# Stencil from a table, first two images by halves, four image buffers with all grays formed earlier, small loads on another queue

### Which function is being tuned?

```python
gray = jnp.einsum('bchw,c->bhw', x, w)[:, None]          # x: (8, 3, 256, 256)
edges = jax.lax.conv_general_dilated(gray, scharr, window_strides=(1, 1), padding='SAME', ...)
edge = jnp.sqrt(jnp.square(edges)).sum(axis=1) / 2
h = edge
K = jnp.einsum('mn,mln->ml', C_re, jnp.exp(at))          # kernel of the long convolution
y = irfft(rfft(u) * rfft(K))                             # u = h, length doubled
h = _layernorm(h + y + u * D)
h = _layernorm(h + ffn(h))                               # router, top 2 of 8 experts, one shared expert
```

### Which lines change?

The stencil comes ready from the host as a table and DVE no longer builds it from bands and taps; ScalarE and DVE still split it into high and low part. The first two images are loaded, turned gray and multiplied by halves, first halves first. There are four image buffers instead of three, the grays of images 4 to 7 are formed earlier in the orders of ScalarE and DVE, and the loads of images 6 and 7 stand ahead of the seam rows of pair 1. Small loads move from ScalarE's queue to SyncE's; the table with the identity goes the other way.

```diff
-        NX = 3
+        NX = 4
@@ sync
-            sp.dma_start(small[:, 0:EARLY], A["small_table"][:, 0:EARLY]).then_inc(s_const, 16)
-            for b in range(NX):
-                load_image(b)
+            for lh in range(LH):
+                for b in range(2):
+                    sp.dma_start(image[:, b, :, lh], x[b, :, lh * P:(lh + 1) * P, :].rearrange("c p m -> p c m")
+                                 ).then_inc(s_image[b] if lh else s_half[b], 16)
+            load_image(2)
             load_image(3)
+            sp.dma_start(small[:, EARLY:], A["small_table"][:, EARLY:]).then_inc(s_late, 16)
+            sp.dma_start(d_row[:], A["D"].rearrange("(a m) -> a m", a=1)).then_inc(s_late, 16)
+            sp.dma_start(dft[:].rearrange("p a b -> p (a b)"), A["dft_table"]).then_inc(s_late, 16)
+            seam_rows(0)
             load_image(4)
-            seam_rows(0)
+            load_image(5)
+            sp.dma_start(wr1[:], ...)
+            ...
             sp.wait_ge(s_kq, MP // KCH)
             for i in range(P // Q):
                 sp.dma_start(taps_k[Q * i:Q * i + Q, :, :], kq[:, i::P // Q, :]).then_inc(s_relay, 16)
-            load_image(5)
-            seam_rows(1)
             load_image(6)
             load_image(7)
+            seam_rows(1)
             seam_rows(2)
@@ scalar
             act.dma_start(params[:], A["params"]).then_inc(s_param, 16)
-            act.dma_start(small[:, EARLY:], ...)
-            ...
+            act.dma_start(stencil_in, A["stencil_table"]).then_inc(s_stencil_in, 16)
+            act.dma_start(small[:, 0:EARLY], A["small_table"][:, 0:EARLY]).then_inc(s_const, 16)
...
-            powers(far_at, range(8), Q)
-            gray_first(0)
-            powers(far_at, range(8, NB), Q).then_inc(s_far, 1)
-            gray_first(1)
-            act.wait_ge(s_st0, 5)
-            act.activation(stencil[:, 0], stencil_parts[:, 0], ACT.Copy).then_inc(s_sth, 1)
-            gray_hi(0)
-            gray_hi(1)
+            gray_first(0, 0)
+            act.wait_ge(s_stencil_in, 16)
+            act.activation(stencil[:, 0].rearrange("p f x l -> p (f x l)"), stencil_in, ACT.Copy).then_inc(s_sth, 1)
+            gray_first(1, 0)
+            powers(far_at, range(4), Q)
+            gray_hi(0, 0)
+            gray_hi(1, 0)
+            gray_first(0, 1)
+            gray_first(1, 1)
+            powers(far_at, range(4, NB), Q).then_inc(s_far, 1)
+            gray_hi(0, 1)
+            gray_hi(1, 1)
             powers(decay_at, range(Q), 1).then_inc(s_decay, 1)
...
             gray_hi(2)
             gray_hi(3)
+            gray_first(4)
+            gray_first(5)
             abs_edges(1)
-            gray_first(4)
+            gray_first(6)
+            gray_first(7)
             abs_edges(2)
-            gray_first(5)
             gray_hi(4)
             gray_hi(5)
...
             abs_edges(3)
-            act.dma_start(wr1[:], ...)
-            ...
-            gray_first(6)
-            gray_first(7)
             gray_hi(6)
             gray_hi(7)
             abs_edges(4)
@@ tensor
-            pe.wait_ge(s_stencil, 1)
             pe.wait_ge(s_pad, 2)
-            edges_inside(0)
+            first_edges()
@@ vector
-            for dy in range(3):
-                dve.tensor_tensor(stencil_parts[:, dy], BAND[dy]...)
-            for dy in (1, 2):
-                ...
-            gray_rest(0)
-            gray_rest(1)
+            gray_rest(0, 0)
+            gray_rest(1, 0)
             dve.wait_ge(s_sth, 1)
...
-            gray_lo(0)
-            gray_lo(1)
+            gray_lo(0, 0)
+            gray_lo(1, 0)
+            gray_rest(0, 1)
+            gray_rest(1, 1)
+            (the decay product c_decay, moved up from behind the seam's stencil)
+            gray_lo(0, 1)
+            gray_lo(1, 1)
...
             gray_rest(4)
+            gray_rest(5)
...
-            gray_rest(5)
+            gray_rest(6)
+            gray_rest(7)
             gray_lo(4)
             gray_lo(5)
             dve.wait_ge(s_kfc, 4)
             products(0)
-            gray_rest(6)
-            gray_rest(7)
             gray_lo(6)
             gray_lo(7)
```

More of the change, by code:

```diff
@@ L51 @@
 assert 2 * FULL + HALF == SLOT_TILES and HALF > E and FIRST < SHARED
-EARLY = 7 * P + 2
+EARLY = 4 * P + 2
 SMALL = EARLY + 2 * P + E * E + 1 + SLOT_TILES
-PARAMS = (("log_dt", MP), ("A_log", 1), ("taps", 18), ("seam_taps", 2), ("C_re", 2 * N_STATE))
+PARAMS = (("log_dt", MP), ("A_log", 1), ("seam_taps", 2), ("C_re", 2 * N_STATE))
 SOFT, GAP = 4, 21
@@ L71, in shape_constants @@
     row, col = pos, freq
-    bands = [(row - col == dy - 1) for dy in range(3)]
     ramp = np.broadcast_to(col, (P, P))
@@ L78, in shape_constants @@
     upto = np.broadcast_to((np.arange(E)[None, :] <= np.arange(E)[:, None]).reshape(1, -1), (P, E * E))
-    small = np.concatenate([np.stack(bands + [row == col, ramp], 1).reshape(P, -1), seam.reshape(P, -1),
+    small = np.concatenate([np.stack([row == col, ramp], 1).reshape(P, -1), seam.reshape(P, -1),
                             1 - is_lo, is_lo, row < col, np.ones((P, P)), upto, pos,
@@ L96, in front @@
     small, eps_t, bank, wr1, br1 = keep["small"], keep["eps"], keep["bank"], keep["wr1"], keep["br1"]
[L97 to L100, removed]
+    IDENT = small[:, 0:P]
+    SEAM = [small[0:18, (2 + i) * P:(3 + i) * P] for i in range(2)]
     IS_HI, IS_LO = small[0:18, EARLY - 2:EARLY - 1], small[0:18, EARLY - 1:EARLY]
@@ L120, in front @@
             at += n
-        taps = param["taps"].rearrange("p (f y x) -> p f y x", f=2, y=3)
         seam_taps = param["seam_taps"][0:18]
@@ L145, in front @@
         shift = sb("shift0", [P, TILES])
-        stencil_parts = prod[:].rearrange("p a b c w -> p (a b c w)")[:, 0:18 * P].rearrange(
-            "p (y f x l) -> p y f x l", y=3, f=2, x=3)
+        stencil_in = prod[:].rearrange("p a b c w -> p (a b c w)")[:, 0:6 * P]
         decay = scratch[:].rearrange("p (q m) -> p q m", q=Q)
@@ L155, in front @@
         s_image = [sem(f"s_image{i}") for i in range(NX)]
+        s_half = [sem(f"s_half{i}") for i in range(2)]
+        s_stencil_in = sem("s_stencil_in")
         s_const, s_param, s_late = sem("s_const"), sem("s_param"), sem("s_late")
@@ L163, in front @@
         s_rows = [sem(f"s_rows{i}") for i in range(PAIRS)]
-        s_st0, s_stencil = sem("s_st0"), sem("s_stencil")
+        s_stencil = sem("s_stencil")
         s_edge = sem("s_edge")
@@ L189, in front, with part_of, grays @@
         KCH = 512 // (2 * NB)
+        PARTS = [(0, 0), (1, 0), (0, 1), (1, 1)] + [(b, None) for b in range(2, B)]
+        def part_of(b, lh):
+            return PARTS.index((b, lh)), slice(0, LH) if lh is None else lh
+        def grays(b):
+            return b + 3
         block = ctx.enter_context(nc.Block())
@@ L197, in load_image @@
                 if b >= NX:
-                    sp.wait_ge(s_glo, b - NX + 1)
+                    sp.wait_ge(s_glo, grays(b - NX))
                 sp.dma_start(image[:, b % NX], x[b].rearrange("c (q p) m -> p (c q) m", p=P)
@@ L204, in seam_rows @@
                 sp.wait_ge(s_pad, 2)
-                sp.wait_ge(s_glo, 2 * g + 2)
+                sp.wait_ge(s_glo, grays(2 * g + 1))
                 if g >= 2:
@@ L216, in seam_rows @@
                         sp.dma_start(to, windows).then_inc(s_rows[g], 16)
-            sp.dma_start(small[:, 0:EARLY], A["small_table"][:, 0:EARLY]).then_inc(s_const, 16)
-            for b in range(NX):
-                load_image(b)
+            for lh in range(LH):
[3 more added lines that the diff above has]
+            load_image(2)
             load_image(3)
+            sp.dma_start(small[:, EARLY:], A["small_table"][:, EARLY:]).then_inc(s_late, 16)
+            sp.dma_start(d_row[:], A["D"].rearrange("(a m) -> a m", a=1)).then_inc(s_late, 16)
+            sp.dma_start(dft[:].rearrange("p a b -> p (a b)"), A["dft_table"]).then_inc(s_late, 16)
+            seam_rows(0)
             load_image(4)
-            seam_rows(0)
+            load_image(5)
+            sp.dma_start(wr1[:], A["Wr1"].rearrange("(c p) r -> p c r", p=P)).then_inc(s_early, 16)
+            sp.dma_start(br1[:], A["br1"].rearrange("(r a) -> r a", a=1)).then_inc(s_early, 16)
+            sp.dma_start(keep["wr2"][:], A["Wr2"]).then_inc(s_early, 16)
+            sp.dma_start(keep["br2"][:], A["br2"].partition_broadcast(P)).then_inc(s_early, 16)
+            sp.dma_start(keep["b1_in"][:], A["b1"].rearrange("e (a p) -> (e a) p", p=P)).then_inc(s_early, 16)
+            sp.dma_start(keep["b2_rows"][:].rearrange("p e m -> p (e m)"),
+                         A["b2"].rearrange("e m -> (e m)").partition_broadcast(P)).then_inc(s_early, 16)
             sp.wait_ge(s_kq, MP // KCH)
@@ L262, in sum_products @@
                     if g == 1 and k == 0:
-                        pool.wait_ge(s_glo, B)
+                        pool.wait_ge(s_glo, grays(5))
                     if g >= 2 and k == 0:
@@ L291, in _, with gray_first, gray_hi @@
```

(91 more changed lines are left out.)

### What does the profiler show before the change?

The page is one execution under the profiler, slowest core; times in us unless marked ns, Lnnn a source line. Parts: engine busy times, 40 slices in busy tenths (PEclk is TensorE's granted clock), DMA queues, the critical chain, the costliest instruction groups (busy, mean ns, idle before and its releaser), DMA issues.

```text
span 499.6 us, 9059 instructions
## 1 busy us (share of the span) xinstructions
PE 446.4 (89%) x3430; PEld 405.4 (81%) x3430; DVE 365.6 (73%) x475; ACT 313.7 (63%) x574; POOL 260.4 (52%) x171
## 2 busy tenths in 40 slices
PE   0789979988699979999999999999999999999970
PEld 0676646434599979999999999999999999999970
DVE  5815897541689963678976878887886998685895
ACT  6574224333775507868886886878676787688532
POOL 3012778860064555428866785869676787351000
PEclk9999999987699989999999999999999999999995
DMA  8415711111000064666877685777587677501904
GB/s 283 131 22 143 274 55 42 37 49 42 1 1 1 1 247 142 239 217 220 284 223 293 205 280 191 247 295 258 195 265 276 212 251 264 190 33 46 313 1 168
DMA packets 28033, 82.89 MB, mean 166 GB/s; under 512 B 3461, under 2 KB 18382, under 8 KB 21206
## 3 DMA queue, kind: packets, MB, share of 16 engines
q1 hardware_dynamic: 23008, 70.08, 42.0%
q0 software_dynamic: 3744, 10.23, 5.3%
q10 hardware_dynamic: 1238, 2.01, 1.1%
HBM read 72.59 MB, written 9.31 MB: 164 GB/s over the span
## 4 chain that ended last, share of the span: by engine, by line
PE 59%; DVE 6%; issue 5%; DMA 1%; ACT 1%; POOL 0%; SPq 0%; DVEq 0%; POOLq 0%
PE psum L1067 27%; PE psum L1052 24%; PE psum L1045 4%; PE psum L1047 2%; DVE hrow L1359 2%; PE psum L1081 2%; DVE stats L1343 1%; DMA raw<-ys_d 1%; DVE h_lo L1165 1%; DMA ys_d<-y,places 1%; PE psum L1092 1%; ACT hrow L1015 0%; POOL ys_d L886 0%; DVE scratch L1159 0%; DVE mv L1347 0%
## 5 line engine op out<-in xcount | busy, mean ns | idle before, releaser
L1067 PE MATMUL psum<-w_hi,h_hi 128*128 128x256 f32 x440 | 127.3, 289 | 4.5 <-issue 4.5
L1052 PE MATMUL psum<-x_split,w_hi 128*128 128x256 f32 x736 | 120.6, 287 | 5.4 <-DVE w_lo L1216 3.0
L1067 PE MATMUL psum<-w_lo,h_hi 128*128 128x256 f32 x440 | 125.0, 284 | 0.0
L1067 PE MATMUL psum<-w_hi,h_lo 128*128 128x256 f32 x440 | 125.0, 284 | 0.0
L1052 PEld LDWEIGHTS psum<-x_split,w_hi 128*128 128x128 f32 x736 | 103.0, 195 | 6.7 <-issue 3.4
L1067 PEld LDWEIGHTS psum<-w_hi,h_hi 128*128 128x128 f32 x440 | 85.0, 193 | 4.6 <-issue 4.6
L1067 PEld LDWEIGHTS psum<-w_lo,h_hi 128*128 128x128 f32 x440 | 85.1, 194 | 0.0
L1067 PEld LDWEIGHTS psum<-w_hi,h_lo 128*128 128x128 f32 x440 | 85.0, 193 | 0.0
L886 POOL DMA_INDIRECT ys_d<-y,places x39 | 70.8, 1816 | 16.0 <-issue 8.1
L1052 PE MATMUL psum<-x_split,w_lo 128*128 128x256 f32 x368 | 74.9, 285 | 0.0
L1165 DVE TENSOR_TENSOR h_lo<-scratch,h_hi 128x1024 fp32r<-128x1024 f32 (+1 forms) x54 | 56.3, 1042 | 24.2 <-POOL h_hi L873 20.9
(11 more groups left out here) (198 smaller groups left out, 802.0 us busy)
## 6 DMA issues: line engine op xcount, KB each, us to landing
raw<-in_W_dram SPq DMA_DIRECT2D x26, 1024.0 KB, 5.1
odd<-in_W_dram SPq DMA_DIRECT2D x26, 1024.0 KB, 5.1
image<-in_x_dram SPq DMA_DIRECT2D x8, 768.0 KB, 5.8
rows_d<-hrow SPq DMA_DIRECT2D x4, 512.0 KB, 2.9
raw<-ys_d SPq DMA_DIRECT2D x8, 256.0 KB, 4.9
odd<-ys_d SPq DMA_DIRECT2D x8, 256.0 KB, 6.5
b_rows<-in_b_dram ACTq DMA_DIRECT2D x1, 1152.0 KB
out_dram<-hrow SPq DMA_DIRECT2D x1, 1024.0 KB, 4.4
```

The costliest lines, as they stand in the source:

```text
L1052: mm = pe.matmul(to, w[:, wpar, c, i], x_split[:, par, part, c, :], start=(n == 0 and c == 0), stop=(n == 2 and c == 1))
L1067: mm = pe.matmul(RB[:, 0:M] if last and j else G2[par][:, j * M:(j + 1) * M], h[:, par, ic, j * P:(j + 1) * P], w[:, wpar, ic, :], start=( ...
```

### How fast was the old version?

| | us |
|---|---|
| median of 3 runs | 499.88 (499.35 to 501.81) |
| the profiled execution, its own time | 501.36 |
| its span in the trace | 499.6 |
| TensorE busy | 446.4 (89%) |
| TensorE's first edge product starts | 15.15 |
| TensorE's first product of the experts' layers | 132.04 |

### Did it help?

New time over old: 0.9945, so faster.

| | before | after |
|---|---|---|
| median of 11 runs, us | 500.61 (499.35 to 501.81) | 497.96 (496.61 to 498.99) |
| the profiled execution, its own time, us | 501.36 | 496.61 |
| its span, us | 499.6 | 494.8 |

The ratio of after to before is 0.9945, 95% interval 0.9931 to 0.9958: 2.65 us less by the medians. So the pair overstates the gain by 2.1 us.

The account below looks back on a forecast made before the run. The prediction took TensorE's nearly always busy chain up to about 110 us as the bound, with everything behind shifting along. Surviving early start 1.0 plus closed gap 3.4 made 4.4 us, giving 495.5 us, range 491.5 to 498.8.

Parts of the forecast that it names:

- the sum behind the forecast: Gains on TensorE's chain up to about 110 us: 1.0 + 3.4 = 4.4 us, giving 495.5 us.
- first term: The 1.0 us of early start expected to survive TensorE's wait for the seam rows of pair 1.
- The first products start near 10 us: TensorE's first edge products, at 15.15 us before, start near 10: no stencil building on DVE, only half of each image needed.
- the decay product, from which the taps are summed, ends at 18 to 19.5 us: Ahead of the state-space sums: the decay product, ending at 20.98 us before, ends earlier, bringing 2 to 3 us forward.
- The rows of pair 1 land near 41.5 us and about 1 us survives: Seam rows, issued after the loads of images 6 and 7, land near 41.5 us against 42.7, keeping about 1 us.
- The clock was named only for the stretch at 109 us: The clock, granted at 0.60 near 109 us, can move the end by a few us either way.
- The gap of 3.36 us ahead of the sixth edge products: TensorE's wait for absolute values at 67.13 us closes through earlier grays of images 6 and 7, giving 3.4 us.
- The way to not faster: Late images 6 and 7 block ScalarE, adding some 5 us at 42.7: 501.5 us; chances same 0.18, slower 0.09.

### Why was the prediction right in its range and wrong in its sum?

The main cause of the outcome: the change wins some 5 us of early start, but puts two image loads and six small loads ahead of the six small copies that bring TensorE the border rows of the second pair of images (the seam rows of pair 1). TensorE then waits 5.08 us for these rows (0.82 before) and works at half clock until 47 us, and the whole early start is gone: when TensorE turns the edges of the first pair into spectra (the spectra of pair 0), the changed kernel is 1.99 us behind. With the small loads put back on ScalarE's queue and the rows put ahead of the images the kernel took 490.99 us (ratio 0.9822 to the kernel before), against 497.96 with the change as it was made (0.9945). What is left of the gain rests on forming the grays of images 6 and 7 before GpSimd begins its spectral sums: with these alone put back late the kernel took 499.49 us, ratio 0.9996.

The kernel did become faster, and 497.96 us lie in the forecast range of 491.5 to 498.8. But the sum behind the forecast was wrong in the sign of its first term, so that the range held is in part luck and owes more to its width than to the sum.

Point by point:

- *The first products start near 10 us; the decay product, from which the taps are summed, ends at 18 to 19.5 us, and 2 to 3 us come forward.* The start was right (9.45 us), the rest too low: the decay product ended at 17.47 us, and the sums of the taps began 4.68 us sooner. One reason is the starting point. The forecast counted from the end of the decay product before (20.98 us), but before the change the sums did not wait for it: they began at 22.20 us, when TensorE was through with its own first edge products. Counted from there, an end at 18 to 19.5 us would have brought 2.7 to 4.2 us.
- *The rows of pair 1 land near 41.5 us and about 1 us survives.* This step failed in size, and its sequel was left out. The rows released TensorE at 42.29 us, where it had gone on at 42.69 before, so 0.40 us survived. The prediction saw where the rows stood in SyncE's queue. It did not count the 1.5 MB of images 6 and 7 in transfer before them: with the rows issued some 2 us sooner from ScalarE's queue TensorE still went on only at 41.86 us, and with the same rows and the images held back at 38.66.
- *The clock was named only for the stretch at 109 us, where it can move the end by a few us.* There it did: some 2.6 us lie between the two traces. That an added wait at 42 us costs clock was missed. The seam products and the filter products (the summed taps turned into spectra) took 5.75 us from 42.29 to 48.04 us, against 3.36 before; with the wait down at 0.18 or 1.20 us the filter products, 4.60 us of this, took 2.69 in both runs. That is 2.39 us on top of the wait, and with it the first term was not +1.0 but -2.0.
- *The gap of 3.36 us ahead of the sixth edge products, at 67 us, closes because the grays of images 6 and 7 are early.* The gap closed and gave 3.93 us (from 2.12 behind to 1.81 ahead). The reason was only half of it. With late grays, but six loads issued from SyncE's queue and no longer by ScalarE, that gap stayed closed too (3.50 us from the spectra of pair 1 to the sixth edge products, 7.07 before), and with early grays and those issues back on ScalarE also (3.14). Either part removes this wait; the late grays cost their 2 us further on, through DVE and GpSimd.
- *The sum 1.0 + 3.4 = 4.4, so 495.5.* In the traces it was -2.1 + 3.9, and 1.57 us were left at the last back-transform; the medians show 2.65.
- *The way to not faster: images 6 and 7 block ScalarE, and some 5 us are added at 42.7 us.* Place and size were right, the mechanism was not. TensorE waited 5.08 us there, but not for ScalarE: image 7 released ScalarE at 41.97 us, and the rows released TensorE at 42.29. ScalarE did become a limit where the images were held until the rows had landed (493.12 us in one run): there TensorE waited 1.31 us for absolute values.

The rest, about 1 us between 1.57 and 2.65, may go with where the clock falls after 105 us, which differs between executions. Leads at the last back-transform do not map one to one onto medians: with the rows put ahead of the images the lead over the changed kernel was 1.82 us and the gain by the ratios about 3 us, with the rows issued from ScalarE's queue 1.21 us and none. No run took this apart; it stays open. So does which of the parts made together (the stencil from a table, the halves, the order of the decay product) brings how much of the early start.

### What carries over to other kernels?

An early start is worth only what the next shared resource lets through. When loads are moved forward, list for each small transfer on the chain what will be in flight ahead of it, in bytes and not only in its own queue: here rows of 6 KB waited for 1.5 MB of images that TensorE did not multiply before 77 us. A new wait on TensorE has to be priced with the clock that it may lose behind it (here 2.39 us on top of 5.08), and an elementwise operation on DVE that reads two tiles from SBUF is best put where GpSimd is idle (here 2.84 us for four, against 7.59).

### What did the runs show of the hardware?

- A wait of TensorE cost clock in some runs and none in others. After waits of 0.18, 0.82 and 1.20 us the filter products took 2.69 to 2.70 us; after 1.96, 2.73, 4.28, 4.63 and 5.08 us they took 5.28, 4.34, 4.38, 5.08 and 4.60. The shortest of the waits that lost the clock had the longest filter products, so the loss did not grow with the wait.
- The landing of a small transfer followed the traffic, not its issuer. From the last issue to TensorE's release the rows took 1.2 and 1.3 us without images in flight (37.44 to 38.66 us from ScalarE's queue, 36.39 to 37.69 from SyncE's), and 2.7 and 4.2 us with them (39.63 to 42.29 from SyncE's, 37.62 to 41.86 from ScalarE's).
- The same gray operation on DVE took 0.69 us with GpSimd idle and 1.37 to 2.71 us with GpSimd adding. The Trainium skill, "SBUF — State Buffer", section "SBUF: two separate sides", names a port pair that the two engines share and that a DVE operation with two SBUF inputs contends for with a reading GpSimd operation; these rows agree with a loss, and show it as up to four times.
